# A causal cross-attention kernel: the mask moved from TensorE to VectorE's row maxima, GpSimd in smaller pieces, no loop

## The edit

The matmul of line 893 and its bf16 identity are gone. VectorE reads the scores from PSUM and a mask row from SBUF, adds them and takes the maximum in one tensor_tensor_reduce, which also writes the sum back to PSUM; a slot with two heads now takes two of these instead of one reduce with two results. The fp32 tensor_tensor instructions of GpSimd that had 512 or 1024 columns are cut into pieces of 256 columns, each with its own count on the semaphore (the step "last", which writes bf16, stays at 512). The loop over iterations 3 to 5 is written out. All three tables are new on every engine; of them only the first lines of MAIN are shown.

```diff
+LOWEST = -3e38
...
 MAIN = {
     "TENSOR": [
-        {0: ["pv13", "n0"], 1: ["n1", "z2", "mT", "V0"], 2: ["pv2"], 3: ["n2"], 4: ["n3", "V1", "n4", "z3"],
-         5: ["oT", "n5", "n6"], 6: ["pv0"], 7: ["n7", "K0"], 8: ["n8", "Q0"], 9: ["n9"]},
...
+        {0: ["n0", "pv13", "z2"], 1: ["mT"], 2: ["V0"], 3: ["n1", "n2", "pv2"], 4: ["n3", "V1", "n4", "n5", "z3"],
+         5: ["n6", "oT"], 7: ["n7", "pv0", "n8", "K0"], 9: ["Q0", "n9"]},
...
+LO_PIECES = 2 * KD
...
-LOOP_FROM, LOOP_TO = 3, BATCHES - 2
-HEAD = range(-1, LOOP_FROM)
-TAIL = range(LOOP_TO, BATCHES + 2)
...
-        ident_b = sb("ident_b", [P, P], bf16)
-
-        mask = sb("mask", [P, 3, P], bf16)
+
+        mask = sb("mask", [P, QT + 1, P], bf16)
+        mask_row = mask[:, 0:QT, :].rearrange("p a n -> p (a n)")
...
-            for rep in HEAD:
-                iteration(rep, rep)
-            with eng.Fori(LOOP_FROM, LOOP_TO) as it:
-                iteration(it, LOOP_FROM)
-            for rep in TAIL:
+            for rep in range(-1, BATCHES + 2):
...
+            pool.wait_ge(consts_built, 3)
+            nc.gpsimd.affine_select(out=ident[:], in_=ident[:], compare_op=ALU.not_equal, fill=1.0, base=0,
+                                    pattern=[[-1, P]], channel_multiplier=1).then_inc(consts_built, 1)
+            nc.gpsimd.affine_select(out=mask[:, QT - 1:QT + 1, :], in_=mask[:, QT - 1:QT + 1, :],
+                                    compare_op=ALU.is_gt, fill=MASKED, base=0,
+                                    pattern=[[0, 2], [-1, P]], channel_multiplier=1).then_inc(consts_built, 1)
+            pool.wait_ge(consts_built, 5)
+            nc.gpsimd.affine_select(out=mask[:, QT, :], in_=mask[:, QT, :], compare_op=ALU.is_gt, fill=0.0, base=0,
                                     pattern=[[0, P]], channel_multiplier=1).then_inc(consts_built, 1)
...
             def low_part(b, T, raw, high_done, done):
                 pool.wait_ge(high_done, b + 1)
-                nc.gpsimd.tensor_tensor(T[1][:], raw[:], T[0][:].bitcast(fp32), ALU.subtract).then_inc(done, 1)
+                for k in range(KD):
+                    for half in (slice(0, S // 2), slice(S // 2, S)):
+                        nc.gpsimd.tensor_tensor(T[1][:, k, half], raw[:, k, half], T[0][:, k, half].bitcast(fp32),
+                                                ALU.subtract).then_inc(done, 1)
...
             def finish(b, u):
-                rows = z[:, 2 * u:2 * u + 2, :]
-                pool.wait_ge(xhat2_done, 4 * b + 2 * u + 2)
-                nc.gpsimd.tensor_tensor(rows, rows, g2_row[:].unsqueeze(1).broadcast_to([P, 2, D]),
-                                        ALU.mult).then_inc(z_scaled, 1)
-                pool.wait_ge(z_scaled, 2 * b + u + 1)
-                nc.gpsimd.tensor_tensor(rows, rows, b2n_row[:].unsqueeze(1).broadcast_to([P, 2, D]),
-                                        ALU.add).then_inc(z_ready, 1)
+                for t in (2 * u, 2 * u + 1):
+                    pool.wait_ge(xhat2_done, QT * b + t + 1)
+                    nc.gpsimd.tensor_tensor(z[:, t, :], z[:, t, :], g2_row[:], ALU.mult).then_inc(z_scaled, 1)
+                for t in (2 * u, 2 * u + 1):
+                    pool.wait_ge(z_scaled, QT * b + t + 1)
...
                 elif kind == "res":
                     pool.wait_ge(res_loaded, 16 * it)
-                    rows = y_of(rep, -1)[:]
-                    nc.gpsimd.tensor_tensor(rows, rows, bo_row[:].unsqueeze(1).broadcast_to([P, QT, D]),
-                                            ALU.add).then_inc(res_ready, 1)
+                    for t in range(QT):
+                        rows = y_of(rep, -1)[:, t, :]
+                        nc.gpsimd.tensor_tensor(rows, rows, bo_row[:], ALU.add).then_inc(res_ready, 1)
...
-                    rows = y_of(rep, -1)[:]
-                    nc.gpsimd.tensor_tensor(rows, rows, g1_row[:].unsqueeze(1).broadcast_to([P, QT, D]),
-                                            ALU.mult).then_inc(y_scaled, 1)
-                    pool.wait_ge(y_scaled, it)
-                    nc.gpsimd.tensor_tensor(rows, rows, b2_row[:].unsqueeze(1).broadcast_to([P, QT, D]),
-                                            ALU.add).then_inc(y_ready, 1)
+                    for t in range(QT):
+                        rows = y_of(rep, -1)[:, t, :]
+                        nc.gpsimd.tensor_tensor(rows, rows, g1_row[:], ALU.mult).then_inc(y_scaled, 1)
+                    for t in range(QT):
+                        rows = y_of(rep, -1)[:, t, :]
+                        pool.wait_ge(y_scaled, QT * (it - 1) + t + 1)
+                        nc.gpsimd.tensor_tensor(rows, rows, b2_row[:], ALU.add).then_inc(y_ready, 1)
...
                 bank, top = scores[:, s % 2, :], maxima[:, r % 2, :, :]
                 if s < 4:
-                    last = nc.vector.reduce_max(top[:, s, 3:4], bank, AX.X)
+                    tiles = [(s, 3, 0)]
                 elif s < 8:
-                    nc.vector.reduce_max(top[:, s - 4, 2:3], bank[:, 0:384], AX.X)
-                    last = nc.vector.reduce_max(top[:, s - 4, 0:1], bank[:, 384:512], AX.X)
+                    tiles = [(s - 4, 2, 0), (s - 4, 0, 384)]
                 else:
-                    h = 2 * (s - 8)
-                    last = nc.vector.reduce_max(top[:, h:h + 2, 1], bank.rearrange("p (h n) -> p h n", h=2), AX.X)
+                    tiles = [(2 * (s - 8), 1, 0), (2 * (s - 8) + 1, 1, 256)]
+                for h, qt, at in tiles:
+                    w = P * (qt + 1)
+                    earlier = mask[:, QT, :] if qt == 0 else mask_row[:, S - w:S]
+                    last = nc.vector.tensor_tensor_reduce(bank[:, at:at + w], bank[:, at:at + w], earlier, 1.0,
+                                                          LOWEST, ALU.add, ALU.max, top[:, h, qt:qt + 1])
                 last.then_inc(nat_read, 1)
...
                 for h, qt, at in tiles:
                     w = P * (qt + 1)
-                    nc.tensor.matmul(bank[:, at:at + w], q_stack[0:STACK, g, h, P * qt:P * qt + P],
-                                     k_stack[0:STACK, g, h, 0:w], start=(at == 0), stop=False)
-
-
-                if s < 4:
-                    diagonal, added = bank[:, 384:512], mask[:, 0, :]
-                elif s < 8:
-                    diagonal, added = bank[:, 256:512], mask[:, 1:3, :].rearrange("p a n -> p (a n)")
-                else:
-                    diagonal, added = bank.rearrange("p (h n) -> p h n", h=2)[:, :, P:2 * P], mask[:, 0:2, :]
-                last = nc.tensor.matmul(diagonal, ident_b[:], added, start=False, stop=True)
+                    last = nc.tensor.matmul(bank[:, at:at + w], q_stack[0:STACK, g, h, P * qt:P * qt + P],
+                                            k_stack[0:STACK, g, h, 0:w], start=True, stop=True)
```

More of the change, by code:

```diff
@@ L58 @@
     "TENSOR": [
[8 rows of a table removed]
[8 rows of a table added]
     ],
     "SCALAR": [
[4 rows of a table removed]
[4 rows of a table added]
     ],
     "VECTOR": [
[10 rows of a table removed]
[10 rows of a table added]
     ],
     "POOL": [
-        {0: ["root2 1"], 1: ["keep 0"], 2: ["lo c"], 3: ["root2 2"], 5: ["out 0", "keep 1"], 6: ["root2 3",
-         "res"], 7: ["last K0", "keep 2"], 9: ["keep 3", "last Q0"]},
[3 rows of a table removed]
[5 rows of a table added]
     ],
@@ L95 @@
     "TENSOR": [
[8 rows of a table removed]
[8 rows of a table added]
     ],
     "SCALAR": [
[4 rows of a table removed]
[4 rows of a table added]
     ],
     "VECTOR": [
[10 rows of a table removed]
[10 rows of a table added]
     ],
     "POOL": [
-        {0: ["root2 1"], 2: ["keep 0", "root2 2"], 4: ["lo c"], 5: ["out 0", "keep 1"], 6: ["root2 3"],
-         7: ["res", "keep 2", "keep 3"], 8: ["last K0", "last Q0"]},
[3 rows of a table removed]
+        {0: ["root2 1"], 1: ["keep 0"], 2: ["lo c", "root2 2"], 3: ["out 0"], 4: ["keep 1"], 5: ["root2 3"],
+         7: ["keep 2", "res", "last K0"], 9: ["keep 3", "last Q0"]},
+        {2: ["keep 0"], 3: ["out 1"], 4: ["last K1", "last Q1"], 5: ["keep 1"], 8: ["keep 2"],
+         9: ["keep 3", "root1 0"]},
+        {4: ["root1 1"], 6: ["keep 0", "keep 1"], 8: ["keep 2", "keep 3"], 9: ["y"]},
+        {6: ["root2 0", "keep 0", "keep 1", "keep 2"], 7: ["lo x"], 9: ["keep 3"]},
     ],
@@ L132 @@
     "TENSOR": [
[8 rows of a table removed]
[8 rows of a table added]
     ],
     "SCALAR": [
[4 rows of a table removed]
[4 rows of a table added]
     ],
     "VECTOR": [
[10 rows of a table removed]
[9 rows of a table added]
     ],
     "POOL": [
-        {0: ["root2 1"], 2: ["keep 0"], 4: ["root2 2", "lo c", "out 0"], 6: ["root2 3", "keep 1"], 7: ["keep 2",
-         "last K0"], 8: ["res", "keep 3"], 9: ["last Q0", "out 1"]},
-        {1: ["last K1"], 2: ["last Q1"], 3: ["keep 0"], 4: ["keep 1"], 6: ["keep 2"], 7: ["keep 3"],
-         9: ["root1 0"]},
-        {2: ["root1 1", "y"], 8: ["keep 0", "keep 1"], 9: ["keep 2", "keep 3"]},
```

(63 more changed lines are left out.)

## What the kernel has to compute

```python
q = split_heads(x @ Wq + bq); k = split_heads(ctx @ Wk + bk); v = split_heads(ctx @ Wv + bv)
scores = einsum('bhqd,bhkd->bhqk', q, k) / sqrt(16)
scores = where(j < i, scores, -1e30)
attn = softmax(scores); attn[:, :, 0, :] = 0
x1 = layer_norm(x + merge_heads(attn @ v) @ Wo + bo, ln1_g, ln1_b)
out = layer_norm(x1 + relu(x1 @ W1 + b1) @ W2 + b2, ln2_g, ln2_b)
```

## Where the time went without the edit

| what | value |
|---|---|
| time, median of 3 (lowest to highest) | 683.92 us (682.42 to 684.76) |
| span of the profiled execution, own clock of the profile | 682.0 us |
| PE busy | 606.1 us, 89% |
| VectorE (DVE) busy | 480.7 us, 70% |
| ScalarE (ACT) busy | 371.1 us, 54% |
| GpSimd (POOL) busy | 297.6 us, 44% |
| mask matmuls, line 893 | 320, summed 83.7 us, mean 262 ns |
| reduce of 128x512, line 713 | 128, summed 84.9 us, mean 681 ns |
| reduce of 128x384, line 715 | 128, summed 70.3 us, mean 549 ns |
| reduce of 128x128, line 716 | 128, summed 35.6 us, mean 278 ns |
| reduce of 128x512 to two maxima, line 719 | 64, summed 43.0 us, mean 685 ns |
| chain that ended last | PE 66%, DVE 14%, the DMA queue of SyncE 10% |

### Its profile

The page is one execution under the profiler, slowest core; times in us unless marked ns, Lnnn a source line. Parts: engine busy times, 40 slices in busy tenths (PEclk is TensorE's granted clock), DMA queues, the critical chain, the costliest instruction groups (busy, mean ns, idle before and its releaser), DMA issues.

```text
span 682.0 us, 13092 instructions
## 1 busy us (share of the span) xinstructions
PE 606.1 (89%) x4396; PEld 409.4 (60%) x4396; DVE 480.7 (70%) x1031; ACT 371.1 (54%) x647; POOL 297.6 (44%) x295
## 2 busy tenths in 40 slices
PE   5089889999999899989999899989999898897495
PEld 3026446656765577557775576556765574566475
DVE  3186767976788769975797768976797767655545
ACT  4305656675477635674477635675377534672150
POOL 5712426432472437542471437443472326245402
PEclk9658989999999999998999999999999998999679
DMA  8552543531345221630335220730324221000000
GB/s 256 152 95 47 132 72 78 117 60 29 52 128 86 48 43 38 159 64 13 61 121 81 46 46 32 163 60 12 76 58 69 48 48 62 33 1 16 16 1 32
DMA packets 38991, 46.92 MB, mean 69 GB/s; under 512 B 11168, under 2 KB 22304, under 8 KB 38944
## 3 DMA queue, kind: packets, MB, share of 16 engines
q1 hardware_dynamic: 38944, 46.31, 32.2%
HBM read 16.65 MB, written 4.19 MB: 31 GB/s over the span
## 4 chain that ended last, share of the span: by engine, by line
PE 66%; DVE 14%; SPq 10%; issue 4%; ACT 3%; POOL 1%; DMA 1%; DVEq 0%; POOLq 0%; ACTq 0%
PE scratch L861 35%; PE o_ps L928 9%; PE scores_T L911 8%; PE scores L883 7%; SPq L415 7%; DVE hid_lo L772 4%; PE scratch L935 3%; PE scores L893 3%; DVE maxima L719 2%; DVE x_T_lo L772 1%; DVE stat L736 1%; DVE y L819 1%; ACT x_T_hi L658 1%; SPq L442 1%; SPq L439 1%
## 5 line engine op out<-in xcount | busy, mean ns | idle before, releaser
L619 ACT ACTIVATE probs<-scores_T 128x512 f32<-128x512 f32 x320 | 185.8, 596 | 150.1 <-PE scores_T L911 149.2
L883 PE MATMUL scores<-qk_stack 96*128 96x384 bf16 (+3 forms) x512 | 127.2, 314 | 41.1 <-DMA qk_stack<-qk_part 18.3
L504 POOL TENSOR_SCALAR_AFFINE_SELECT probs<-probs 128x512 f32<-128x512 f32 x128 | 83.4, 662 | 165.3 <-ACT probs L619 164.9
L911 PE MATMUL scores_T<-qk_stack 98*128 98x384 bf16 (+3 forms) x512 | 123.7, 305 | 3.9 <-DMA qk_stack<-shift 3.0
L713 DVE TENSOR_REDUCE maxima<-scores 128x1 f32<-128x512 f32 x128 | 84.9, 681 | 30.7 <-PE scores L893 30.0
L520 POOL TENSOR_TENSOR rstd<-ve,minus_half 128x1 f32<-128x1 f32 (+1 forms) x48 | 29.7, 620 | 154.2 <-DVE ve L745 129.0
L772 DVE TENSOR_TENSOR hid_lo<-whole,hid_hi 128x512 fp32r<-128x512 f32 x64 | 68.7, 1082 | 38.0 <-ACT hid_hi L658 38.0
L883 PEld LDWEIGHTS scores<-qk_stack 96*128 96x128 bf16 x512 | 43.6, 99 | 78.6 <-DVE maxima L719 22.9
L928 PE MATMUL o_ps<-probs,v_aug 128*32 128x512 f32 (+3 forms) x1024 | 90.3, 449 | 0.1
L893 PE MATMUL scores<-mask,ident_b 128*128 128x256 bf16 (+1 forms) x320 | 83.7, 262 | 0.0
L911 PEld LDWEIGHTS scores_T<-qk_stack 98*128 98x128 bf16 x512 | 41.2, 98 | 68.2 <-issue 32.4
(11 more groups left out here) (126 smaller groups left out, 1185.7 us busy)
## 6 DMA issues: line engine op xcount, KB each, us to landing
qk_stack<-qk_part SPq DMA_DIRECT2D x384, 64.0 KB, 2.4
c_in<-in_ctx_T_dram SPq DMA_DIRECT2D x8, 512.0 KB, 4.9
x_in<-in_x_T_dram SPq DMA_DIRECT2D x8, 512.0 KB, 3.9
out_dram<-z SPq DMA_DIRECT2D x16, 256.0 KB, 3.0
y<-in_x_dram SPq DMA_DIRECT2D x7, 512.0 KB, 3.6
probs<-in_L_xattn_W_dram SPq DMA_DIRECT2D x1, 1024.0 KB, 8.6
v_aug<-in_L_xattn_W_dram SPq DMA_DIRECT2D x1, 1024.0 KB, 10.9
qk_stack<-shift SPq DMA_DIRECT2D x64, 4.0 KB, 1.7
```

Source lines behind the costliest of these rows:

```text
L504: nc.gpsimd.affine_select(out=part, in_=part, compare_op=ALU.is_gt, fill=0.0, base=0, pattern=[[0, GH], [1, P]], channel_multiplier=-1).th ...
L619: nc.scalar.activation(dst, bank, ACT.Exp, scale=SCALE).then_inc(exp_done, 1)
L883: nc.tensor.matmul(bank[:, at:at + w], q_stack[0:STACK, g, h, P * qt:P * qt + P], k_stack[0:STACK, g, h, 0:w], start=(at == 0), stop=False)
L911: last = nc.tensor.matmul(bank[:, at:at + S - P * kt], k_stack[0:SHIFTED, r, h, P * kt:P * kt + P], q_stack[0:SHIFTED, r, h, P * kt:S], st ...
```

## Expected

The prediction took PE's own work to bound the steady part, with VectorE the next limit. PE's 35 us saving less 15 us of waits gave 684 - 35 + 15 = 664 us, range 643 to 692.

## On the chip

Faster: a run takes 6.5% less time than it did.

The changed kernel takes 639.62 us (median of 4 runs, 638.06 to 641.24) against 683.17 us for the kernel before (681.6 to 684.76, 4 runs). The ratio is 0.9348 with a 95% interval of 0.9324 to 0.9372.

What follows compares the result with a forecast made beforehand.

Steps and rivals of the forecast that it cites:

- PE's own work bounds the kernel there: Steady stretch: PE busy 76.8 of 80 us at full clock sets the time, VectorE next at 62.7, 14 us behind.
- Blocked time given back to VectorE: VectorE's hid_lo and other fp32 steps: shorter GpSimd pieces halve the time blocked behind GpSimd, -20 us on VectorE.
- The mask matmul costs PE 0.11 us: PE's score matmuls: each of 320 mask matmuls removed saves about 0.11 us, 35 us in all, not their summed 83.7.
- VectorE grows by 10 us plus up to 81 us for reading out the maxima: VectorE's row maxima: paired slots add 10 us, accumulator readout at most 159 ns for each of 512 instructions; likeliest growth 30.
- Waits eat 15 us of the gain: Likeliest case: VectorE stays just behind PE, and waits take some 15 us of PE's 35 us gain.
- The way to end at 705 us: Steady part: readout costs its full 159 ns, VectorE gains 60 us and becomes the bound; slower had chance 0.19.
- The loop's end is worth 1 or 2 us: Loop over the middle iterations: writing it out saves 1 or 2 us.

## Afterwards

### Why the prediction was wrong

The main cause of the measured outcome: PE did not run on its own work alone in the kernel before. In every batch of the steady part VectorE sat for 5.06 us in two subtractions (hid_lo, the low part of the hidden layer) that had to wait for two 1024-column instructions of GpSimd (2.38 and 2.69 us), and PE then stood still for 2.48 us, waiting for VectorE's row maxima. With just these two instructions of GpSimd cut into 256-column pieces and the loop written out, which by itself is worth nothing, the kernel took 664.35 us, 3.0% less, a good 20 of the 44 us. With all pieces it was 4.0% less, with pieces and new step order 4.7%, and with the mask moved as well 6.5%. So 31 of the 44 us came without the mask, most of them from this one wait, and moving the mask added the last 13 us.

Point by point:

- **"PE's own work bounds the kernel there", from 76.8 us busy out of 80.** This is the step that failed. The 3.2 us that were missing got no term. 2.48 of them were one wait a batch, and taking it away was worth 20 us. A busy share of 96% says nothing on what the other 4% are. The waits of PE in one batch of the kernel before name VectorE's maxima with 2.5 us.
- **Blocked time given back to VectorE, 20 us, as a credit to VectorE only.** That hid_lo's 1082 ns held time blocked behind GpSimd was recognised, and it was sized too small: with all pieces and nothing else but the loop changed, hid_lo lost 19 us in all, the normalising of the second layer norm (xhat2) 14 us and another low part (x_T_lo) 3 us. Worse, it was booked on an engine that was said to have slack. Its price was not its length but where it lay: ahead of a reduce that PE waited for. The term was left out of PE's sum. With the new step order alone one hid_lo a batch still took 2.67 us behind GpSimd, PE had other work just then, and the kernel took 657.36 us.
- **The mask matmul costs PE 0.11 us, 35 us in all.** Somewhat too much. From its start to the next, a mask of 256 columns took 0.11 us and one of 128 columns 0.06 us between score matmuls, and 0.09 us was the cost ahead of a product, where 0.11 was read. Over a batch PE was busy 2.9 us less without the 40 masks, 72 ns each, which makes 23 us in eight batches. What it is worth in time is another matter, and depends on the rest: with the mask alone moved, in the old step order with long instructions, the kernel took 687.06 us, 0.4% slower than before. With the pieces it was worth 1.1%, with pieces and new order 1.8%, and with the new order and long instructions 2.4%.
- **VectorE grows by 10 us plus up to 81 us for reading out the maxima, less the 20 given back: likeliest 30.** Too much. The readout takes 140 ns, but starts together with the next instruction and lies inside it. Put against the kernel that differs only in the mask, VectorE is busy 2.9 us more a batch (52.9 to 55.7), 23 us for eight. Over all it fell by 22 us, since less time was blocked.
- **Waits eat 15 us of the gain.** They did the reverse in the changed kernel: PE's idle time fell from 3.3 to 1.5 us a batch. Where the mask alone was moved, waits and a slower clock ate all of the gain.
- **The way to end at 705 us: the full price of the readout makes VectorE the bound.** This did not follow from its own numbers. 60 us more over eight batches would have put VectorE at some 71 of the 80 us, still below PE's 76.8.
- **The loop's end is worth 1 or 2 us.** Written out alone the kernel took 684.38 us, ratio 0.9997 (0.9971 to 1.0023): nothing that can be measured.
- **The direction was right, and the size too small:** 20 us forecast, 44 measured, and 639.6 us lies below the range that began at 643. That it was faster at all owes less to the reason given, the mask, than to the wait that was left out of the sum: moved alone, the mask made the kernel no faster.

What the 20 us of the one wait are made of: the profiled execution with the loop alone written out and the one with step y in pieces differ by 20.3 us. Six standstills of 2.48 us make 14.9 of them. Some 2.9 us more lie in the same stretch of the kernel, where with the long instructions the clock fell to its 1.2 GHz level behind two of the six standstills. Another 2.2 us lie ahead of the first steady batch and stay unexplained.

What else stays open: that the mask moved alone gained nothing is shown, and why is read from traces. Set against the kernel before, one batch of that run has 2.1 us more idle time of PE, nearly all of it waits for VectorE's maxima, and its busy time is 1.3 us less. The run that has the moved mask, the old order and GpSimd's pieces has 1.6 us less busy time for the same matmuls, at full clock. No run moves the mask with a clock that does not fall and the waits left in, so the two shares are not shown apart. Why the pieces other than step y bring another 1% in the old order was not taken apart either.

### What to carry to other kernels

Before a busy share near 100% is taken for the bound, ask for the waits of that engine in one period: one wait of 2.5 us in 75 was worth more than 320 matmuls. A VectorE subtraction with both inputs in SBUF was held here for as long as the GpSimd instruction beside it ran, so either cut GpSimd's work short (4.0% with the pieces alone) or order it where nobody waits for VectorE, or beside VectorE work that reads PSUM (4.1% with the new order alone). One of the two brought most of it, and both together 4.7%. Work taken off the busiest engine paid only where the engine that got it was in time: the moved mask was worth nothing with the wait in place and 1.1 to 2.4% where the pieces or the new order had taken it away. So remove the wait first and then move the work.

### What the runs showed of the hardware

- An accumulator read behind a tensor_tensor_reduce is listed with 140 ns, 512 times, 71.5 us summed, and costs almost nothing: the next instruction starts at the same time. From start to start a sum of 512 columns with its read takes 0.61 us, and the plain reduce of 512 columns in the kernel before took 0.60 us. The Trainium skill says in "VectorE: DVE Perf Modes", section "Two Vector instructions with no wait between them", that an operation which also writes out its accumulator is two instructions; the trace agrees.
- The same 512-column tensor_tensor_reduce with one input in PSUM and one in SBUF took 701 ns on average in the kernels with long and with short GpSimd instructions alike. In the changed kernel with GpSimd's long instructions put back, two of them ran 0.70 and 0.73 us (at 220.72 and 221.34) while GpSimd's 1024-column instruction was under way (220.03 to 222.41), so GpSimd did not block them.
- After a standstill of PE of 3.09 us the granted clock went to 0.50, the 1.2 GHz level, in every batch; after 2.48 us it did so in some (once in six of the kernel before, twice in six with the loop written out). In the seven other kernels, which have no wait of PE over 1.4 us there, it was 1.00 from 150 to 530 us.
- GpSimd's first instruction of step y takes 2.38 us over 1024 columns, 2.81 us in four pieces, and 3.71 us in four pieces when two hid_lo come between.
